# FFN weight quantisation in parts within the correlation, table blanking in the FFN stage, results stored by the sync engine, lag rows loaded per batch

## The diff under test

The blanking leaves `stage_weights` and is issued by the sync engine in the FFN stage, in rows of 8 KB from 66 partitions. In the correlation the sync engine issues all stores, three batches behind the loads, and one skewed load of lag rows for each batch. The FFN weights (280 groups of 16 for each partition) are quantised there in eight parts, VectorE taking the scaling in even batches and the rounding in odd ones, GpSimd the settling. The lag stage keeps the sum and the choice, takes the transposes of the FFN weights between them, and loads the first x and values of the next stage ahead; its matrix products with constant operands come before those with lag rows. The diff, cut:

```diff
-            @block.scalar
-            def _(act):
-                act.wait_ge(blanks, 2)
-                for q in range(4):
-                    rows = table[q * (ROWS // 4) * P:(q + 1) * (ROWS // 4) * P]
-                    act.dma_start(rows.rearrange("(a p) o -> p a o", p=P), unused[:]).then_inc(k.blanked, 16)
-                act.dma_start(x3n[B * S:B * S + P], blank[:]).then_inc(k.blanked, 16)
-                act.dma_start(out[B * S:B * S + P], blank[:, 0:D]).then_inc(k.blanked, 16)
-                act.wait_ge(k.blanked, 16 * 6)
...
+        GU, DN = 2 * FCH * D // BLK // (B // 2), CH * FF // BLK // (B // 2)
+        w_amax, w_scale, w_inv = (sb("a_w_" + n, [P, GU + DN]) for n in ("amax", "scale", "inv"))
...
+                def load_in(n, i, p):
+                    sp.wait_ge(xn_ready, n + 1)
...
+                def store_keys(n, i, p):
+                    sp.wait_ge(k_low, n + 1)
...
+                def store_out(n, i, p):
+                    sp.wait_ge(y_out, n + 2)
...
+                    sp.wait_ge(v_out, n + 2)
+                    sp.sem_inc(k.seen, 1)
+                    sp.dma_start(ctx_vo[bass.ds(n, 1)].rearrange("b (t p) d -> p (b t) d", p=P), vo[:, p]).then_inc(st_v[p], 16)
...
+                def skewed(n, i, p):
+                    sp.wait_ge(st_y[p], i * 16 + 16)
+                    sp.sem_inc(k.seen, 1)
+                    sp.dma_start(k.rows[:, bass.ds(n, 1)].rearrange("p b s -> p (b s)"),
+                                 bass.AP(tensor=lag_rows.tensor, offset=n * (P * (S + P)), ap=[[S + P + 1, P], [1, S]])).then_inc(k.rows_in, 16)
+
...
+                for n in range(4):
+                    load_in(n, n // 2, n % 2)
+                    if n == 3:
+                        store_keys(0, 0, 0)
+                        store_out(0, 0, 0)
+                with sp.Fori(0, B // 2 - 2) as i:
...
+                        load_in(i * 2 + 4 + p, i + 2, p)
+                        store_keys(i * 2 + 1 + p, i + p, 1 - p)
+                        store_out(i * 2 + 1 + p, i + p, 1 - p)
+                        skewed(i * 2 + p, i, p)
+                for n in range(B - 3, B):
+                    store_keys(n, n // 2, n % 2)
+                    store_out(n, n // 2, n % 2)
+                    skewed(n - 1, (n - 1) // 2, (n - 1) % 2)
+                skewed(B - 1, B // 2 - 1, 1)
+                for p in range(2):
+                    sp.wait_ge(st_v[p], 16 * (B // 2))
+                    sp.wait_ge(st_k[p], 16 * (B // 2))
...
+                def settle_weights(i):
+                    pool.wait_ge(w_stretched, i + 1)
...
+                    nc.gpsimd.tensor_tensor(w_val[:], w_tmp[:], w_unit[:], ALU.subtract)
+                    pool.drain()
+                    for part, at in weight_parts(i):
+                        m = nc.gpsimd.tensor_tensor(part, w_val[:, at], w_scale[:, at].unsqueeze(2).to_broadcast([P, at.stop - at.start, BLK]),
+                                                    ALU.mult)
+                    m.then_inc(k.w_settled, 1)
...
+                        rest(i * 2 + p, p)
+                        low(i * 2 + p, p)
+                    settle_weights(i)
...
+                def scale_weights(i):
...
+                    after(dve, k.w_settled, i)
+                    dve.sem_inc(w_scaled, 1)
+                    for part, at in weight_parts(i):
+                        nc.vector.tensor_reduce(w_amax[:, at], part, X, ALU.max, apply_absolute_value=True)
+                    dve.drain()
+                    nc.vector.tensor_scalar(w_scale[:], w_amax[:], 1.0 / 6.0, 1e-12, ALU.mult, ALU.max)
+                    dve.drain()
+                    nc.vector.reciprocal(w_inv[:], w_scale[:])
+                    dve.drain()
+                    nc.vector.tensor_scalar(w_inv[:], w_inv[:], TIES_DOWN, None, ALU.mult)
+                    dve.drain()
+                    for part, at in weight_parts(i):
+                        nc.vector.tensor_tensor(w_val[:, at], part, w_inv[:, at].unsqueeze(2).to_broadcast([P, at.stop - at.start, BLK]),
+                                                ALU.mult)
+
+                def stretch_weights():
...
+                    dve.drain()
+                    nc.vector.tensor_scalar(w_unit[:].bitcast(I32), w_val[:].bitcast(I32), EXPONENT, None, ALU.bitwise_and)
+                    dve.drain()
+                    nc.vector.tensor_scalar(w_unit[:], w_unit[:], 1.0, ROUND_HALF, ALU.max, ALU.mult)
+                    dve.drain()
+                    nc.vector.tensor_tensor(w_tmp[:], w_val[:], w_unit[:], ALU.add).then_inc(w_stretched, 1)
...
-                    dve.wait_ge(stored, n + 1)
+                    if p == 0:
+                        scale_weights(i)
+                    else:
+                        stretch_weights()
+                    after(dve, st_y[p], i * 16)
+                    dve.sem_inc(w_scaled, 1)
...
+                dve.wait_ge(k.ffn_loaded, 16 * 5)
...
-                skew = bass.AP(tensor=lag_rows.tensor, offset=0, ap=[[S + P + 1, P], [P * (S + P), B], [1, S]])
-                sp.dma_start(rows[:], skew).then_inc(loaded, 16)
+                for n in range(2):
+                    load_mixed(sp, k, x, ctx_vo, n, n)
                 sp.wait_ge(w_ready, 1)
                 sp.dma_start(mix_rows.rearrange("b (r u) -> b r u", r=2), twice[:]).then_inc(stored, 16)
                 sp.wait_ge(stored, 16)
+                for n in range(2):
+                    load_weights(sp, k, mix_rows, n, n)
 
...
+                def turn_weights(first, end):
+                    for r in range(first, end):
...
+                        m.then_inc(w_turned, 1)
...
+                for c in range(CH):
+                    nc.tensor.matmul(ps_m[:, 0:S], k.xsum[:, c], k.qlag_wide[:, c], start=(c == 0), stop=False)
+                for c in range(CH):
+                    nc.tensor.matmul(ps_m[:, 0:S], k.ones[:, 0:B], k.bqbk_wide[:, c], start=False, stop=False)
+                pe.wait_ge(k.rows_in, 16 * B)
                 for b in range(B):
-                    nc.tensor.matmul(ps_m[:, 0:S], k.onecol[:, B - 1 - b:2 * B - 1 - b], rows[:, b],
-                                     start=(b == 0), stop=False)
-                for c in range(CH):
-                    nc.tensor.matmul(ps_m[:, 0:S], k.xsum[:, c], k.qlag_wide[:, c], start=False, stop=False)
-                for c in range(CH):
-                    m = nc.tensor.matmul(ps_m[:, 0:S], k.ones[:, 0:B], k.bqbk_wide[:, c], start=False, stop=(c == CH - 1))
+                    m = nc.tensor.matmul(ps_m[:, 0:S], k.onecol[:, B - 1 - b:2 * B - 1 - b], rows[:, b], start=False, stop=(b == B - 1))
                 m.then_inc(pe_done, 1)
+                pe.wait_ge(k.w_settled, B // 2)
+                turn_weights(0, 1)
                 pe.wait_ge(mean_ready, 1)
                 nc.tensor.matmul(ps_a[:, 0:S], k.ones[0:B, 0:1], mean[:], start=True, stop=True).then_inc(pe_done, 1)
+                turn_weights(1, 4)
                 pe.wait_ge(sel_ready, 1)
                 nc.tensor.matmul(ps_b[:, 0:S], k.ones[0:1, 0:B], sel[:], start=True, stop=True).then_inc(pe_done, 1)
+                turn_weights(4, CHUNKS)
...
+                weights_out(0, 4)
                 act.wait_ge(z_ready, 1)
                 nc.scalar.activation(e[:], z[:], ACT.Exp, bias=peak[:], accum_out=total[:]).then_inc(e_ready, 1)
+                weights_out(4, CHUNKS)
...
-                for j, (m, groups) in enumerate(matrices):
-                    after(dve, settled, j - 1)
-                    fp4_stretch(nc, dve, m, groups, work[j % 2]).then_inc(stretched, 1)
                 dve.wait_ge(pe_done, 1)
                 nc.vector.tensor_scalar(mean[:], ps_m[:, 0:S], 1.0 / D, None, ALU.mult).then_inc(mean_ready, 1)
                 dve.wait_ge(pe_done, 2)
...
+def load_mixed(sp, k, x, ctx_vo, n, p):
+
+    sp.dma_start(k.x_in[:, p], x[bass.ds(n, 1)].rearrange("b (t p) d -> p (b t) d", p=P)).then_inc(k.mix_in[p], 16)
+    sp.dma_start(k.vo_in[:, p], ctx_vo[bass.ds(n, 1)].rearrange("b (t p) d -> p (b t) d", p=P)).then_inc(k.mix_in[p], 16)
+
+
+def load_weights(sp, k, mix_rows, n, p):
+
+    sp.dma_start(k.mix[:, p], bass.AP(tensor=mix_rows.tensor, offset=n * (2 * S) + 1,
+                                      ap=[[1, P], [P, TT], [1, S]])).then_inc(k.mix_in[p], 16)
...
+                sp.wait_ge(blanks, 2)
+                for q in range(2):
+                    rows = table[q * (ROWS // 2) * P:(q + 1) * (ROWS // 2) * P].rearrange("(p a t) o -> p a (t o)", p=ROWS // 4, t=P)
+                    sp.dma_start(rows, unused[:].rearrange("p t o -> p (t o)").unsqueeze(1).to_broadcast([ROWS // 4, 2, P * LINE])).then_inc(k.blanked, 16)
+                sp.dma_start(x3n[B * S:B * S + P], blank[:]).then_inc(k.blanked, 16)
+                sp.dma_start(out[B * S:B * S + P], blank[:, 0:D]).then_inc(k.blanked, 16)
...
+                sp.wait_ge(k.blanked, 16 * 4)
...
-                def weights():
```

(184 more changed lines are left out.)

4 lines of the change are left out of this document (removed).

## The program it belongs to

```python
# layer 0, attention: correlation of q and k over the sequence, best lags, softmax, rolled values
corr = irfft(rfft(q) * conj(rfft(k)))
mean_value = corr.mean(axis=(1, 2))
_, index = top_k(mean_value.mean(axis=0), 5)
weights = softmax(mean_value[:, index], axis=-1)
agg = sum(roll(v, index[i]) * weights[:, i] for i in range(5))
x = x + agg @ Wo.T + bo
# layer 0, FFN
def fp4_quant_dequant(x):
    xb = x.reshape(shape[:-1] + (shape[-1] // 16, 16))
    scale = maximum(max(abs(xb), axis=-1) / 6.0, 1e-12)
    return _GRID[searchsorted(_MID, abs(xb / scale))] * sign(xb) * scale
gate, y = fp4_linear(x, w_gate), fp4_linear(x, w_up)
x = x + fp4_linear(silu(gate) * y, w_down)
```

## Baseline

| what | value |
|---|---|
| time, median of 3 runs (lowest to highest) | 1368.02 us (1366.96 to 1370.53) |
| the profiled execution: its own time, its span | 1371.83 us, 1370.2 us |
| TensorE, VectorE, ScalarE, GpSimd busy in the span | 81%, 58%, 32%, 56% |
| correlation, 38.64 to 170.93 us: TensorE, VectorE, GpSimd busy | 109.43, 75.31, 67.10 us |
| lag stage, 181.75 to 238.77 us: TensorE, VectorE, GpSimd busy | 13.31, 42.15, 18.54 us |
| granted TensorE clock in these two stretches, share of full speed | 0.92, 0.59 |
| DMA share (mean of 16 engines) and rate in these two stretches | 57% at 190 GB/s, 22% at 62 GB/s |

### Profiler output for the unedited kernel

How to read it: one execution, slowest core, us unless ns; L and a number is a source line. 1 busy time by engine, 2 the same in 40 slices (tenths; PEclk the granted TensorE clock), 3 DMA queues, 4 the chain that set the end, 5 groups by cost and what they waited for, 6 DMA issues and landing times. The chain is left out here.

```text
span 1370.2 us, 24498 instructions
## 1 busy us (share of the span) xinstructions
PE 1111.4 (81%) x6053; PEld 765.6 (56%) x6054; DVE 796.5 (58%) x1905; ACT 438.6 (32%) x820; POOL 771.1 (56%) x995
## 2 busy tenths in 40 slices
PE   2688830789999999944999999999725999999995
PEld 2576610456666666622565566655423677777773
DVE  1456565488888888744778878787432223323221
ACT  0343300222222222111655556654401233323221
POOL 1255632176566666632566788787752566555553
PEclk8699975899999999975999999999956999999997
DMA  8466521211111110013565566655101444343332
GB/s 152 128 222 204 197 91 45 48 47 43 26 46 43 26 46 0 0 51 92 133 147 143 146 177 171 150 137 154 59 20 32 66 68 64 62 62 62 62 62 31
DMA packets 140984, 120.50 MB, mean 88 GB/s; under 512 B 61329, under 2 KB 124818, under 8 KB 140930
## 3 DMA queue, kind: packets, MB, share of 16 engines
q1 hardware_dynamic: 78690, 75.31, 21.2%
q0 software_dynamic: 22848, 33.48, 11.9%
q10 hardware_dynamic: 39392, 11.08, 3.9%
HBM read 78.68 MB, written 40.73 MB: 87 GB/s over the span
## 5 line engine op out<-in xcount | busy, mean ns | idle before, releaser
L1394 DVE TENSOR_REDUCE c_negmax<-c_ps_s 128x2 f32<-128x512 f32 x256 | 164.4, 682 | 43.6 <-PE c_ps_s L1621 43.0
L1955 PE MATMUL e_ps_h<-w,e_xT 128*128 x568 | 182.9, 465 | 1.5 <-ACT e_xT L1853 1.5
L925 PE MATMUL f_ps_h<-guT,b_qT 128*128 128x352 f32 x512 | 163.7, 474 | 3.8 <-ACT b_qT L772 3.7
L1357 ACT ACTIVATE c_probs<-c_ps_t 128x1024 f32<-128x1024 f32 x128 | 131.1, 1025 | 107.2 <-PE c_ps_t L1633 106.0
L1830 POOL DMA_INDIRECT out_dram<-e_y,e_row x71 | 112.1, 1578 | 66.8 <-DVE e_y L1896 35.3
L1646 PE MATMUL c_ps_o<-c_probs,c_va 128*32 128x256 f32 x1024 | 122.2, 385 | 11.8 <-POOL c_probs L1174 11.8
L1955 PEld LDWEIGHTS e_ps_h<-w,e_xT 128*128 128x128 f32 x568 | 103.3, 192 | 48.6 <-issue 3.9
L925 PEld LDWEIGHTS f_ps_h<-guT,b_qT 128*128 128x128 f32 x512 | 97.7, 196 | 58.4 <-issue 10.1
L1824 POOL DMA_INDIRECT e_x<-x3n,e_idx x71 | 69.8, 983 | 85.4 <-DVE e_idx L1902 78.5
L936 PE MATMUL f_ps_d<-dnT,f_hqT 128*128 128x256 f32 (+1 forms) x384 | 97.2, 396 | 18.5 <-DVE x L843 16.5
L1972 PE MATMUL e_ps_y<-w,e_gT 128*128 (+1 forms) x426 | 105.6, 384 | 5.2 <-DVE e_y L1896 5.2
(11 more groups left out here) (297 smaller groups left out, 2145.6 us busy)
## 6 DMA issues: line engine op xcount, KB each, us to landing
k_parts<-a_kp POOLq DMA_DIRECT2D x16, 384.0 KB, 3.0
c_kst<-k_parts SPq DMA_DIRECT2D x32, 192.0 KB
q_parts<-c_qp SPq DMA_DIRECT2D x16, 384.0 KB, 9.1
c_qst<-q_parts SPq DMA_DIRECT2D x32, 192.0 KB
w<-in_L_ffn_w_dram ACTq DMA_DIRECT2D x8, 704.0 KB, 5.2
a_x<-in_x_dram SPq DMA_DIRECT2D x16, 256.0 KB, 4.2
a_ctx<-in_ctx_dram SPq DMA_DIRECT2D x16, 256.0 KB, 4.7
a_ck<-in_ctx_heads_dram SPq DMA_DIRECT2D x16, 256.0 KB, 3.2
```

The lines of the kernel that those rows point to most:

```text
L925: a = nc.tensor.matmul(ps_h[:, q, 0:HALF], qT[:, p, t, c], k.guT[:, c, q * HALF:(q + 1) * HALF], start=(c == 0), stop=(c == CH - 1))
L1357: nc.scalar.activation(probs[:, g % 4], ps_t[:].rearrange("p h (t s) -> p h t s", t=TT), ACT.Exp).then_inc(exp_done, 1)
L1394: nc.vector.tensor_reduce(negmax[:, h], ps_s[:, j].rearrange("p (t s) -> p t s", t=TT), X, ALU.max, negate=True).then_inc(max_done, 1)
L1955: m = nc.tensor.matmul(ps_h[:, p, q, 0:EF], xT[:, p, c], w1[:, bass.ds(off + (c * 2 * EF + q * EF), EF)], start=(c == 0), stop=(c == CH - 1))
```

## Measured

New time over old: 0.9649, so faster.

The changed kernel takes 1318.59 us (median of 4 runs, 1314.52 to 1325.53) against 1367.49 us before (median of 4). The ratio is 0.9649 with a 95% interval from 0.9600 to 0.9698: 48.9 us less, inside the range that was given, where 61 were forecast.

A forecast was written before the change was run, and what follows sets the result against it. The prediction held that waits, no single engine, bound the changed part. Its terms, 17.5 + 8 + 6 + 27 + 3, were summed to 61 us less, all on the path: 1307 us, range 1295 to 1322.

The forecast's parts named there:

- Blanking: First stage: table blanking issued from ScalarE's queue delays the next stage; hidden in the FFN stage, about 17.5 us less.
- The key store at the end of the correlation: Correlation's end: after VectorE's last work the stage waits for the key store; earlier stores make it 5, not 10.8 us.
- The lag stage without weights: Lag stage: without VectorE's weight quantisation ahead of the first mean, about 30 us remain of 57, 27 less.
- The weight transposes under the chain of the lag stage: FFN stage's start: the weight transposes that stood there go under the lag stage's chain, 3 us less.
- The correlation, 8 us less: Correlation: sync-engine stores end the waits, VectorE gets weight parts, TensorE is busy 109 of 132 us; 132 to 124.
- a ring of waits: Correlation: GpSimd waits for the ctx_vo store before taking the next keys, VectorE then for x; sync-engine stores break it.
- the price of 2 us: Correlation: VectorE's weight parts cost some 2 us a batch, scaled down from 1536-wide rows of the stage after.
- The rival named in the prediction: Correlation: seven ordered transfers in one queue delay each of 16 batches over 4 us, near 1378 us; slower: chance 0.03.

## Review

### Why the prediction was right in the total and wrong in a term

The kernel got 48.9 us faster (1367.49 to 1318.59 us). The main cause is that three waits went: the table blanking that ended the first stage, the stores that GpSimd issued and waited for in the correlation, and the key store at that stage's end. The weight quantisation, which looks like the centre of the change, brings almost nothing of it: it takes 25.9 us out of the lag stage and puts 23.7 into the correlation. With the weights quantised in the lag stage again and all else as changed, the kernel took 1323.2 us: against 1366.9 before, so 43.6 us of the gain are left. Moving the blanking alone took 15.1 us off the kernel before (1351.7 us). The 28.5 us between these two kernels are the sync engine's stores, the lag rows loaded per batch, and the loads and transposes that moved. By stages, the correlation without weight parts takes 118.3 us where it took 132.3 (130.1 with the blanking moved alone), the wait at its end 2.9 where it was 10.8; in that kernel the FFN stage is some 5 us shorter and the lag stage 2. Which of the moved pieces gave which share was not run apart; it is read from the stages.

Term by term, as the prediction put it (its five terms add up to 61.5 us; it wrote 61, and 1307 us):

- Blanking, 17.5 us less: right. The first stage ends at 21.0 and not 38.6 us, and the FFN stage that took it in is no longer for it. Run alone, the move gave 15.1 us.
- The key store at the end of the correlation, 6 us less: right in kind, and 8.0 in the trace.
- The lag stage without weights, 27 us less: right in size, 57.0 to 28.7 us, since VectorE's 33 us of quantisation held the mean up there.
- The weight transposes under the chain of the lag stage, 3 us less: the FFN stage is 3.3 us shorter, which is within what the stages after it vary by.
- The correlation, 8 us less, from 132 to 124: this is the step that failed. It took 142.0 us, 9.7 more, a miss of 18 us, larger than the miss of the whole, 12. The prediction saw that a ring of waits would be broken: GpSimd waited for a store before it took the next keys, and the next load of x stood behind those keys in the queue. But it then took TensorE (busy 109 of 132 us) for what is left to bound the stage, priced VectorE's new work at some 2 us a batch, and let it lie in idle time without asking what idle time would be left.

That the total still came out within the range of 1295 to 1322 us, 3.4 us from its upper end, is partly luck: the other four terms were together some 4 us larger than forecast, and the stages behind, whose code is the same, took 4.2 us less in these traces, which no step of the prediction gives.

The idle time was itself the ring: in the kernel before, VectorE waited 34.3 us for x in twelve batches, because x was loaded behind a queue that waited for GpSimd's stores. Without the ring and without the weight parts the stage shrinks to TensorE's pace, 118.3 us, and VectorE has only 1.7 us a batch to spare (23.3 us of waiting in 14 batches), 27 in all. The parts put 3.1 us a batch on it (42.9 us in 14), 49 in all. The difference, 22 us, is what the parts should cost, and the run with the weights back in the lag stage shows 23.7: the changed kernel's VectorE is busy 122.5 of 142.0 us and waits for other engines 1.4 us in 112.

Why 3.1 and not 2: the prediction scaled its price down from VectorE's rows in the lag stage, where GpSimd subtracts no keys. In the correlation VectorE's addition of 560 elements took 1.63 us while GpSimd subtracted keys, and 0.74 us with GpSimd idle; a scaling of 35 elements took 1.04 and 0.20. With that subtraction of GpSimd's left out, so that the lowest key part is missing, the kernel took 1307.1 us, 11.5 less, and the correlation 129.5; the same weight operations took 2.1 us a batch (25.2 us in 12). So the price of 2 us was right for VectorE by itself. By these figures some 12 of the 18 us missed belong to GpSimd's work beside VectorE (a small share of them to the scaling of x, not the weights), and the other 5.5 to the idle time that went; this split is an estimate. The Trainium skill's page "SBUF — State Buffer", section "Who interferes with whom", says that VectorE's second pair of ports is also GpSimd's only one, that this pair is an exclusive lock, that a VectorE instruction with two inputs in SBUF contends for it with a GpSimd instruction that reads SBUF, and that the order of issue decides which of the two blocks. This trace agrees: GpSimd's subtraction, begun 0.12 us ahead, takes 1.16 us, and VectorE's addition is 0.89 us longer beside it.

The rival named in the prediction, that seven transfers a batch in one queue, in order, hold every batch up by over 4 us, did not come about. With the keys' load put behind the stores, so that ScalarE's 17.4 us of waiting for key stores vanished, the kernel took 1320.6 us, the same within its spread; and with the weights quantised in the lag stage the correlation took 118.3 us with the same seven transfers in that queue. The transfers are not what sets the pace.

### What to carry to other kernels

Before work is moved into a stage because an engine idles there, ask what that idle time is made of: if the same change takes the wait away, the idle time goes with it, and the slack to use is what is left at the next bound. Sum each engine's busy time of the stage with the new work on it, not only that of the engine that was busiest before. And price VectorE's work by rows that have the same GpSimd instructions beside them, since here that doubled the addition.

### What the runs showed of the hardware

A VectorE scaling of 35 elements took 0.18 us alone and 1.18 us when a GpSimd subtraction of 1.16 us had begun 0.01 us ahead of it (at 121 us of the changed kernel); where the scaling began 0.09 us ahead of the subtraction, it kept its 0.18 us (at 38 us). The reciprocal of the same 35 elements kept its 0.38 us wholly beside such a subtraction (at 38 us), and a reduction of 384 elements its 0.54 us while 0.37 us of it lay beside one (at 153 us). The issue of the table's 2.16 MB took 23.96 us of ScalarE's queue as four transfers in rows of 64 bytes, and 2.01 us of the sync engine's as two transfers in rows of 8 KB; queue, number and row size changed together and were not run apart. TensorE's granted clock in the correlation was on average 0.89 in the changed kernel, with 113.3 us for its 512 products, and 0.96 without the weight parts, with 106.3 us. With VectorE still the bound it was 0.93 with the key store first and 0.96 without the lowest key part, so what lowered it is not shown; and VectorE waited for TensorE only 1.4 us in 112.
